# Reordering the TensorE stream of a fused mix, attention and expert kernel: centre, transposes, variance and squares at other places

### What is the reference?

```python
# mix: T = 8 layers of two recurrences along the sequence, then relu
for _ in range(T):
    up = relu(a + shift_r(up) @ W2.T + b2)
    down = relu(a + shift_l(down) @ W2.T + b2)
h = relu(c + (shift_r(up) @ W4.T + b4) + (shift_l(down) @ W4.T + b4))
# attention: gated linear recurrence on the normed h, as a scan over the 256 tokens
xn = (h - mean(h)) / sqrt(var(h) + 1e-5)
q, k, v, i, f, o = projections of xn
M = f_s * M + i_s * outer(v, k);  n = f_s * n + i_s * k
out = sigmoid(o) * (M @ q) / max(abs(n @ q), 1e-6)
h = h + out / sqrt(mean(out * out) + 1e-8) * norm_scale
# experts: 8 experts of three layers with batch norm, weighted by a softmax router
h = h + sum_e w_e * expert_e(layernorm(h))
```

### What does the change do?

- The centring matmuls of group `it` (`norm_center`) go from behind the first mix layer of turn `it + 1` to the end of turn `it`, behind the transposes of the values. In turn 2 the folding of the norm into the router's and experts' weights (`fold`) stands behind them; before it stood between turns 2 and 3.
- In turns with a mix, the transposes of the attention's values stand behind the mix's last sums and the denominators, and no longer between the first and second half of the final part-sums. They use the banks QB[2], QB[3] and TB[2] instead of QB[0], QB[1] and QB[2]. ScalarE copies them out behind the mix's last relu.
- In turns with `late` the variance of the first norm is interleaved with the first two bank sums of layer 1, of which bank 0 now uses the off-diagonal quadrants; before it stood behind layer 1.
- The first projection (forget gate) stands ahead of layer 2, the second remains behind it.
- On ScalarE, the attention's squares stand ahead of relu 0, relus 0, 1, 2 each one step later in the order, and the squares of the output norm behind relu 2. On VectorE the normed values stand ahead of relu 1.
- TensorE waits for the constant matrices ahead of turn 0.

```diff
--- before.py
+++ after.py
@@ -200,6 +200,9 @@
 
         def den_bank(it, h, mix, plain):
             return QB[2 + h][:, :] if plain else TB[2 + h][:, :] if mix else QB[h][:, :]
+
+        def turned_bank(i, mix):
+            return (QB[2], QB[3], TB[2])[i] if mix else QB[i]
 
         def relu_done(engine, it, k, j):
 
@@ -282,7 +285,7 @@
         ahead = {n: sem("ahead_" + n) for n in ("l1_mm", "h1", "l2_mm", "h2")}
 
         SWAPPED = {(k, late): (1, 3) for k in range(1, 8) for late in (False, True)}
-        SWAPPED[3, True] = (1, 2, 3)
+        SWAPPED[1, True], SWAPPED[3, True] = (0, 1, 3), (1, 2, 3)
         turned = {(j, k, late): sum(j in SWAPPED[i, late] for i in range(1, k)) % 2
                   for j in range(4) for k in range(1, 9) for late in (False, True)}
 
@@ -625,13 +628,13 @@
                 last_late = it == G + 1 and not plain
                 if plain:
                     settle(act, it, mix, att, late)
-                if mix:
-                    after(act, s["fin_mm"], 2 * it)
-                    relu(it, 0)
-                if late:
+                def squares_out():
                     for h in range(2):
                         act.wait_ge(s["hr_out"], 2 * l + h + 1)
                         nc.scalar.activation(SQL[:, hs(h)], HR[:, hs(h)], ACT.Square).then_inc(s["sqo_out"], 1)
+
+                if late and not mix:
+                    squares_out()
                 if att:
                     if not plain:
                         after(act, s["ik_out"], 2 * a)
@@ -645,7 +648,8 @@
                     ahead_h1(5)
                     ahead_h2(4)
                 if mix:
-                    relu(it, 1)
+                    after(act, s["fin_mm"], 2 * it)
+                    relu(it, 0)
                 if att:
                     if not plain:
                         after(act, s["oe_out"], 2 * a)
@@ -661,7 +665,7 @@
                     ahead_h1(1)
                     ahead_h2(0)
                 if mix:
-                    relu(it, 2)
+                    relu(it, 1)
                 if att and plain:
                     att_plain(a, ga)
                 if att and not plain:
@@ -674,6 +678,11 @@
                         act.wait_ge(s["f_out"], 2 * a + h + 1)
                         nc.scalar.activation(LF_UT[:, hs(h)], LF_UT[:, hs(h)], ACT.Ln, bias=1.0)\
                             .then_inc(s["l_out"], 1)
+                if mix:
+                    relu(it, 2)
+                if late and mix:
+                    squares_out()
+                if att and not plain:
                     nc.scalar.preload_act_table_set(SIGMOID)
                     for h in range(2):
                         act.wait_ge(s["proj_mm"], 12 * a + 2 + h + 1)
@@ -747,12 +756,15 @@
                     relu(it, 7)
                 if it == 1:
                     row_deviations()
-                if att and not plain:
+                def values_turned():
                     for h in range(2):
                         act.wait_ge(s["ut_mm"], 2 * a + h + 1)
-                        nc.scalar.activation(LF_UT[:, hs(h)], QB[h][:, :], ACT.Identity).then_inc(s["ut_out"], 1)
+                        nc.scalar.activation(LF_UT[:, hs(h)], turned_bank(h, mix)[:, :], ACT.Identity).then_inc(s["ut_out"], 1)
                     act.wait_ge(s["ut0_mm"], a + 1)
-                    nc.scalar.activation(UT0[:, :], QB[2][:, :], ACT.Identity).then_inc(s["ut0_out"], 1)
+                    nc.scalar.activation(UT0[:, :], turned_bank(2, mix)[:, :], ACT.Identity).then_inc(s["ut0_out"], 1)
+
+                if att and not plain and not mix:
+                    values_turned()
                 if att:
                     for h in range(2):
                         act.wait_ge(s["den_mm"], 2 * a + h + 1)
@@ -761,6 +773,8 @@
                 if mix:
                     act.wait_ge(s["fin_mm"], 2 * it + 1)
                     nc.scalar.activation(hh(gm, 0), TB[0][:, :], ACT.Relu).then_inc(s["h1_a"], 1)
+                if att and not plain and mix:
+                    values_turned()
 
             turn(0, True, False, False)
             act.wait_ge(derived, 3)
@@ -832,13 +846,15 @@
                                    XB[D * r:D * r + KA, buf, 512 * j:512 * j + 512], start=(k == 0), stop=True)
                 mm.then_inc(s["mix_mm"], 1)
 
-            def first_layer(it, buf):
+            def first_layer(it, buf, plain):
 
                 for j in range(4):
                     if j < 2:
                         after(pe, s["h1_v" if j else "h1_a"], it)
                     else:
                         after(pe, s["den_sq"], 2 * it + j - 5)
+                        if j == 2 and not plain:
+                            after(pe, s["ut0_out"], it - 1)
                     inputs(0, j, buf, False)
 
             def bank_sum(it, k, j, late):
@@ -851,9 +867,10 @@
 
             def layer(it, k, buf, late, beside=None):
 
+
                 for p in range(2):
-                    if p == 1 and late and k == 3:
-                        for h, j in enumerate((3, 2)):
+                    if beside and p == (k == 3):
+                        for h, j in enumerate((3, 2) if p else (0, 1)):
                             beside(h)
                             bank_sum(it, k, j, late)
                     else:
@@ -905,6 +922,25 @@
                                    start=True, stop=True)
                 mm.then_inc(done, 1)
 
+            def norm_center(a, ga, plain):
+
+                for h in range(2):
+                    if not plain:
+                        after(pe, s["at_out"], GB * a - 1 + h)
+                    pe.wait_ge(s["h1_v" if h else "h1_a"], a + 1)
+                    center(QB[h], h, hh(ga, h), s["lnc_mm"])
+
+            def fold():
+
+
+                pe.wait_ge(folded, 2)
+                pe.wait_ge(bn_ready, 8)
+                pe.wait_ge(s["h1_a"], 3)
+                pe.wait_ge(s["h1_v"], 3)
+                pe.matmul(TB[0][:, 0:E], center_mat[:, :], wr[:, :], start=True, stop=True)
+                pe.matmul(TB[1][:, :], center_mat[:, :], fw1[:, :, :].rearrange("q p c -> q (p c)"),
+                          start=True, stop=True).then_inc(fold_mm, 1)
+
             def same_half(bank, mat, src, done):
 
                 for r in range(2):
@@ -948,7 +984,7 @@
                                    AT[:, SB * k + n, T:T + C], start=False, stop=True)
                 mm.then_inc(s["av_mm"], 1)
 
-            def final(it, buf, late, between=None, beside=None):
+            def final(it, buf, late, beside=None):
 
 
                 for p in range(2):
@@ -966,8 +1002,6 @@
                 for j in range(4):
                     relu_done(pe, it, 7, j)
                     part_sum(j, j // 2, False).then_inc(s["fin_first"], 1)
-                if between:
-                    between()
                 pe.wait_ge(s["fin_first"], 4 * it + 4)
                 for p in range(2):
                     if beside:
@@ -1016,13 +1050,15 @@
                         pe.wait_ge(x_again, 32 * N_PART * (gm + 1))
                     else:
                         pe.wait_ge(x_in[buf], 32 * N_PART * (it // 2 + 1))
-                    first_layer(it, buf)
-                if att:
-                    for h in range(2):
-                        if not plain:
-                            after(pe, s["ut_out"], 2 * a + h - 1)
-                        pe.wait_ge(s["h1_v" if h else "h1_a"], a + 1)
-                        center(QB[h], h, hh(ga, h), s["lnc_mm"])
+                    first_layer(it, buf, plain)
+                def variance(h):
+                    pe.wait_ge(s["sq_out"], 2 * a + h + 1)
+                    if not plain:
+                        after(pe, s["hr_out"], 2 * a + h - 1)
+                    same_half(QB[2 + h], mean_mat, SQ[:, hs(h)], s["var_mm"])
+
+                if plain and att:
+                    norm_center(a, ga, plain)
                 if last:
                     ahead_step(0)
                 if last_late:
@@ -1030,23 +1066,22 @@
                     pe.wait_ge(s["den_sq"], 2 * G - 1)
                     pe.transpose(QB[0][0:1, 0:P], wide_f[:, 0:1], ident[:, :]).then_inc(range_mm, 1)
                     ahead_step(5)
-                if mix:
-                    layer(it, 1, buf, late)
-                if att:
-                    for h in range(2):
-                        pe.wait_ge(s["sq_out"], 2 * a + h + 1)
-                        if not plain:
-                            after(pe, s["hr_out"], 2 * a + h - 1)
-                        same_half(QB[2 + h], mean_mat, SQ[:, hs(h)], s["var_mm"])
+                among_sums = mix and late and not plain
+                if att and not among_sums:
+                    for h in range(2):
+                        variance(h)
+                if mix:
+                    layer(it, 1, buf, late, variance if among_sums else None)
                 if last:
                     pe.wait_ge(s["den_sq"], 2 * G - 2)
```

(46 more changed lines are left out.)

### Where does the old version spend its time?

The page is one execution under the profiler, slowest core; times in us unless marked ns, Lnnn a source line. Parts: engine busy times, 40 slices in busy tenths (PEclk is TensorE's granted clock), DMA queues, the critical chain, the costliest instruction groups (busy, mean ns, idle before and its releaser), DMA issues.

```text
span 558.8 us, 11816 instructions
## 1 busy us (share of the span) xinstructions
PE 527.7 (94%) x4698; PEld 239.5 (43%) x4698; DVE 402.9 (72%) x699; ACT 378.3 (68%) x671; POOL 142.7 (26%) x156
## 2 busy tenths in 40 slices
PE   6999999999999999999999998787999999999994
PEld 5534454444454454454454443333533333333331
DVE  6338989948948948948948936962388888666664
ACT  1668879769769769869869869775345445555551
POOL 9400201331141141241241241140032232313110
PEclk8999999999999999999999999997799999999998
DMA  3340000000000000000000000000002122121122
GB/s 69 90 98 2 1 22 1 2 22 2 1 22 1 2 22 2 1 23 2 1 3 0 1 2 1 0 2 6 1 1 39 21 39 37 22 39 20 23 36 39
DMA packets 41147, 10.05 MB, mean 18 GB/s; under 512 B 39670, under 2 KB 39838, under 8 KB 41086
## 3 DMA queue, kind: packets, MB, share of 16 engines
q1 hardware_dynamic: 39941, 8.32, 8.2%
q0 software_dynamic: 768, 0.69, 0.5%
q10 hardware_dynamic: 376, 0.21, 0.1%
HBM read 4.62 MB, written 4.59 MB: 16 GB/s over the span
## 4 chain that ended last, share of the span: by engine, by line
PE 72%; DVE 16%; ACT 5%; issue 5%; DMA 1%; ACTq 0%; DVEq 0%
PE TB L849 12%; PE QB L1217 10%; PE TB L983 10%; PE TB L991 5%; PE QB L991 4%; PE QB L884 4%; PE QB L904 4%; PE TB L963 3%; PE TB L831 3%; PE QB L928 3%; PE QB L911 2%; PE TB L911 2%; DVE U L1317 2%; ACT LF_UT L671 2%; DVE AT L1336 2%
## 5 line engine op out<-in xcount | busy, mean ns | idle before, releaser
L849 PE MATMUL TB<-U,w2T 64*64 64x512 f32 x896 | 144.6, 604 | 0.3 <-ACT U L551 0.3
L551 ACT ACTIVATE U<-TB 128x512 f32<-128x512 f32 x176 | 96.7, 596 | 40.9 <-PE TB L831 40.5
L782 ACT ACTIVATE E<-TB,bn_t 128x512 f32<-128x512 f32 x112 | 70.9, 684 | 67.8 <-PE TB L983 67.8
L831 PE MATMUL TB<-X,w_in 42*64 42x512 bf16 x512 | 75.1, 386 | 3.8 <-DMA X<-x_parts_by_row 2.3
L983 PE MATMUL TB<-XN,fw 64*64 64x512 f32 x512 | 71.0, 605 | 4.0 <-issue 3.7
L849 PEld LDWEIGHTS TB<-U,w2T 64*64 64x64 f32 x896 | 49.4, 135 | 38.2 <-issue 17.5
L884 PE MATMUL QB<-XC_IS,wproj 64*64 64x512 f32 x384 | 61.6, 604 | 3.2 <-ACT LI L680 2.7
L1317 DVE TENSOR_SCALAR U<-TB 128x512 f32<-128x512 f32 x80 | 52.5, 685 | 15.4 <-PE TB L831 15.3
L1217 PE MATMUL QB<-E,fwo 64*64 64x512 f32 x224 | 58.0, 590 | 0.8 <-DVE E L1662 0.8
L1217 PE MATMUL QB<-E,fwo_sw 64*64 64x512 f32 x224 | 57.3, 590 | 0.0
L1662 DVE SCALAR_TENSOR_TENSOR E<-QB,t_neg,AT 128x512 f32<-128x512 f32 x54 | 38.1, 746 | 21.8 <-PE QB L991 21.8
(11 more groups left out here) (252 smaller groups left out, 949.1 us busy)
## 6 DMA issues: line engine op xcount, KB each, us to landing
result<-V SPq DMA_DIRECT2D x64, 64.0 KB, 1.8
X<-x_parts_by_row SPq DMA_DIRECT2D x45, 48.0 KB
XN<-in_ffn_v SPq DMA_DIRECT2D x2, 256.0 KB, 4.6
XN<-in_ffn_g SPq DMA_DIRECT2D x2, 256.0 KB, 5.8
x_parts_by_row<-XN SPq DMA_DIRECT2D x3, 112.0 KB, 2.7
fw<-in_ffn_W POOLq DMA_DIRECT2D x2, 128.0 KB, 3.3
XN<-in_x SPq DMA_DIRECT2D x1, 224.0 KB, 2.9
X<-x_parts_by_row ACTq DMA_DIRECT2D x3, 48.0 KB
```

Of the source, the lines that this page charges most:

```text
L551: nc.scalar.activation(U3[:, 2 * j:2 * j + 2, 1:T + 1], rowsof(TB[j][:, :]), ACT.Relu)\
L782: nc.scalar.activation(H1[i % 2][:, k, :], TB[k][:, :], ACT.Relu, bias=bn_t[:, 0, p:p + 1]).then_inc(b["h1"], 1)
L831: mm = pe.matmul(TB[j][half[out_half], :], w_in[D * r:D * r + KA, 0, :], XB[D * r:D * r + KA, buf, 512 * j:512 * j + 512], start=(k == 0), ...
L849: pe.matmul(TB[j][half[r ^ (j in SWAPPED[k, late])], :], w2T[half[r], D * r:D * r + D], U3[half[r], 2 * j:2 * j + 2, 2 * down:2 * down + T ...
```

### How fast was the old version?

| | |
|---|---|
| time, median of 3 runs | 560.83 us (560.64 to 561.67) |
| the profiled execution's own time | 560.58 us |
| its span | 558.8 us |
| PE busy | 527.7 us (94%) |
| DVE busy | 402.9 us (72%) |
| ACT busy | 378.3 us (68%) |
| POOL busy | 142.7 us (26%) |
| PE's share of the chain that ended last | 72% |

### What was expected?

TensorE was taken as busy nearly throughout, so its packing and operand waits count. Net -0.15 us per turn over six turns (-1 us) and about 1 us from the fold summed to -2 us: 558.8 us, range 554.8 to 562.8.

### Did it help?

The edit cost 0.69% of the run time.

The changed kernel took 565.96 us (median, 563.46 to 566.53) against 560.98 us of the kernel before (559.25 to 561.67) in the same comparison: ratio 1.0069, 95% interval 1.0045 to 1.0092. It is slower, by the ratio about 3.9 us, while the two medians lie 5.0 us apart. The profiled execution took 565.56 us, with a span of 563.8 us. The median of the kernel before was 561.1 us beside the first four experiments and 561.49 us beside the last two.

A forecast was written before the change was run, and what follows sets the result against it.

The forecast's parts named there:

- Half a matmul round back: End of the turn: denominators directly behind the part-sums, row no longer cut by full-array transposes, 0.4 to 0.5 us gained.
- ScalarE's copies end late: End of the turn: three copies end some 1.3 us after the transposes; centre fills 0.86 us, 0.45 us new waiting.
- That cancels.: End of the turn: the gain of 0.4 to 0.5 us and 0.45 us of new waiting ahead of the values offset each other.
- strongest way to the other side: Relu of layer 0 no longer hidden, values and normed values each wait 0.4 us longer in six turns: 563.5 us.
- Layers 1 and 2: Variance paired with layer 1's sums, forget gate's projection ahead of layer 2: net -0.15 us per turn.
- better packing: Layers 1 and 2 with variance, up to the projection: 6.0 us before, 5.2 us if packed.
- 0.7 us of waiting for the normed values: Ahead of layer 2: the forget gate's projection needs the normed values, behind the ScalarE pair, and waits 0.7 us.
- 0.7 to 0.9 us back: Until the second set of projections: earlier forget gates and squares off ScalarE's front give back about 0.7 to 0.9 us.
- The fold inside turn 2 saves about 1 us: Weights' folding, once alone between two turns with a 0.9 us wait behind it, costs about 1 us less inside the turn.
- Six turns alike: Whole kernel: the net of -0.15 us per turn was counted over six turns, as -1 us.
- The sum: Whole kernel: -2 us, giving 558.8 us.

The follow-up runs named there:

- the first four experiments: Changed kernel with old layers 1 and 2 (574.13 us), third copy on VectorE (564.58), first denominator ahead of the wait (566.01), or turn 8's first-norm squares first (562.67).
- the last two: Kernel before with transposes moved and fold inside turn 2 (570.38 us), and kernel before with only the centre moved behind the values (566.34 us).

### Why was the prediction wrong?

The prediction was 558.8 us, faster by 2 us, with a range up to 562.8; measured were 565.96 us against 560.98, slower by 0.69% (0.45% to 0.92%). The main cause: at the end of each turn the transposes of attention's values were put behind the mix's last sums, and with them ScalarE's three copies went behind two squares and the last relu. Attention's values cannot start before the last copy. Before the change they started 5.54 us behind the final part-sums, after it 7.02 us. With the transposes moved, the fold of the weights inside turn 2 and all else as before, the kernel took 570.38 us instead of 561.49, and each full turn 43.56 us instead of 42.08; this is 1.48 us per turn, and the fold is in none of these turns. That ScalarE's row is the bound is shown from two more sides: one of its copies given to VectorE took 0.32 us off the turn, and the row begun 0.29 us earlier, by a first denominator that does not wait for the part-sums, took 0.29 us off. Moving the centre as well gave 0.12 us back, the reordering of layers 1 and 2 another 1.06 us, which leaves the 0.30 us that a full turn lost. Most of the loss of the whole sits in turns 2 and 8, with 2.35 and 1.45 us.

Point by point:

- **Half a matmul round back, because the transposes no longer cut the row of sums (0.4 to 0.5 us).** Missed; nothing came back. The denominators started 2.34 us behind the part-sums, where the transposes had started at 2.20. Between the two halves of the final sums TensorE waits for its own first half, since the second adds to the same banks; before, the transposes stood at that place and needed no such wait. Sums, denominators and transposes together took 5.54 us before and 5.67 us after, where the prediction counted on 5.09. With the first denominator put ahead of the wait it started at 1.72 us, and still the transposes came at 4.20 us against 4.21.
- **ScalarE's copies end late, the centre fills 0.86 us, 0.45 us of waiting stays.** The size was right: 1.35 us from centre to values, of which 0.86 us is the centre, leaves 0.49 us.
- **"That cancels."** The half round and the 0.45 us of waiting were to cancel, so that the new end of a turn cost nothing. This is the step that failed. It set a gain that did not exist against the wait, and it took the centre's 0.86 us as moved for nothing, as though its old place would shrink by that much. The old place was free time: the centre stood while ScalarE made the first layer's relu. With the centre alone moved behind the values, TensorE idled 0.52 us for that relu, 0.13 us came back, 0.92 us was paid, and the kernel took 566.34 us instead of 561.49 (full turns 42.87 us). With centre and transposes both moved and layers 1 and 2 as before, a full turn took 43.44 us and the kernel 574.13 us instead of 561.1. So the end of the turn costs 1.36 us where the sum had it at zero: 0.58 us from the half round that did not come, 0.04 us from the wait, and 0.74 us because the old place shrank by 0.12 us and not by 0.86. The prediction did name the uncovered relu, but only in its strongest way to the other side (563.5 us, outside its own range) and not as a term; that way also had both waits 0.4 us longer than estimated, and neither was.
- **Layers 1 and 2: better packing, 0.7 us of waiting for the normed values, 0.7 to 0.9 us back, so -0.15 us per turn.** The terms as given add up to this only if the packing (6.0 to 5.2 us) is part of what comes back. The direction was right, the size was not: the changed kernel's turn is 1.06 us shorter than the one that has the new end of the turn and the old layers. The normed values were waited for, but only by weight loads. The timeline of PEld in the changed kernel has them:

```profile
209.17 0.19 PEld L901 LDWEIGHTS QB<-XC_IS,wproj 64*64 64x64 f32 x4 [0.38 <-DVE XC_IS L1498]
209.76 0.14 PEld L901 LDWEIGHTS QB<-XC_IS,wproj 64*64 64x64 f32 x2 [0.40 <-DVE XC_IS L1498]
```

  Sums of layer 1 ran until 209.10 and beyond, so the matmuls never stood still for it, and the variance now fills the time in which the first layer's relu is made. Part of the 1.06 us is therefore the repair of what the centre's move had opened. How large that part is stays open, as no kernel was run with the new layers and the old end of the turn.
- **The fold inside turn 2 saves about 1 us.** Right: the turn with the fold took 43.32 us instead of 44.29, which against the 0.30 us that other turns lost is 1.27 us. With the centre at its old place, the turn with the fold took 43.55 us against 43.56 of the others, so that the fold alone stood wholly in TensorE's wait for the copies.
- **Six turns alike.** Missed twice: a full turn lost 0.30 us, but two turns lost much more. The turn that ends in the sums of turn 2 lost 2.35 us. In it the centre needs VectorE's last relu of turn 1, and VectorE was still deriving the experts' constants (71.13 is the start of that relu in the timeline of DVE, against 69.36 for ScalarE's half), so the centre's second half waited and the values started at 8.46 us instead of 7.02. The relu itself stood 6.62 us behind the part-sums before as well, where the centre came later and did not meet it:

```profile
71.05 0.17 DVE L1464 TENSOR_SCALAR t_neg<-t_pos 128x8 f32<-128x8 f32 x1
71.13 0.68 DVE L1634 TENSOR_SCALAR HH<-TB 128x512 f32<-128x512 f32 x1
```

```profile
71.96 1.07 PE L921 MATMUL QB<-HH,center_mat 64*64 64x512 f32 x4 [0.66 <-DVE HH L1634]
```

  With the centre at its old place and the transposes moved, these values started at 7.07 us and the turn took 44.05 us; with the centre moved too it took 45.45. So it is the centre that meets the late relu. That the constants make the relu late is read from the trace; a kernel with them moved was not run. And turn 8, which has no mix, lost 1.45 us: its chain begins at the last values, 1.48 us later than before, and goes through ScalarE's squares. With the squares of the first norm taken ahead of those of the output norm, 0.99 us of it came back and the kernel took 562.67 us.
- **The sum.** Between the two profiled executions the work's order accounts for -0.05 + 2.35 - 0.97 + 1.17 + 1.45 = +3.95 us, near the measured ratio of 1.0069, which is 3.9 us. The remaining 1.05 us of their distance goes with the clock: the start at a mean of 0.91 instead of 0.83 (-0.92 us), and the stretch behind turn 8's transposes at 0.77 instead of 0.84 (+1.97 us with what follows). Executions at the same mean clock agree with this: at 0.981 the kernel before took 559.93 us and the changed one 563.46, at 0.975 561.06 to 562.97 us against 565.56 and 566.40.

### What carries over to other kernels?

On an engine that works in order, a piece of work has no fixed price: put where the engine would wait anyway it costs nothing, as long as the wait lasts, and taken from there it gives almost nothing back. So before moving a block, ask of its old place what would be waited for without it (here the first layer's relu, 0.5 us), and of its new place which other engine's row now ends last (here ScalarE's row of two squares, a relu and three copies). Count evictions in a row on the other engine as carefully as matmuls on the first, and look at the first and last turns by themselves: here two turns that differ from the rest lost 2.35 and 1.45 us, an ordinary one 0.30.

### What did the runs show of the hardware?

- The clock adds a scatter of some microseconds that is as large as the effects here. The same kernel, the one with the first denominator ahead of the wait, took 562.33 us at a mean granted clock of 0.982 and 568.18 us at 0.966. The levels are full speed (2.4 GHz) and half of it (1.2 GHz), and the low one was granted at the start, behind turn 8 and at the very end, where TensorE had stood idle for stretches of 2.1 us and more. The same idle time did not always bring it: at turn 8's transposes TensorE had stood for 2.95 us in the kernel before and the clock stayed full, in the changed kernel for 2.96 us and it was half from 365.5 to 368.8 us. The Trainium skill, "TensorE: Matmul & The Clock Gate", section "What's actually happening", names these two states and finds no step between them; the traces here agree, with 1.0 or 0.5 in every half microsecond over the low stretches of both kernels but those in which the level changes. The starts of the matmuls in turns 4 to 7, by contrast, repeat within 0.02 us from turn to turn and from trace to trace of the same order, with one exception of 0.13 us, so changes of 0.3 us per turn can be read from them when the total time cannot tell.
- A matmul whose operands are ready doesn't pass a wait that stands ahead of it in TensorE's order. The Trainium skill, same page, section "Step-by-step: what each phase is for", says that only weight loads are pulled ahead and that matmuls stay in program order. The traces agree: the first denominator was ready by 1.72 us behind the part-sums, as the kernel shows in which it stands ahead of the wait, and behind the wait it started at 2.34 us.
